# Layer 0's mixer context on one core: ScalarE's loop over 25 pairs written out

## The chip, the cores and the metric

The kernel runs on one core of a Trainium2 chip. The metric is the device time of one execution in microseconds (us). Several runs give a median; one further execution is recorded by the hardware profiler, and every row below is from it.

## The reference, cut to what matters

The program is a graph network over 6250 nodes of 256 features. The mixer of layer 0 is four blocks of linear attention and a feed-forward. Of each block the kernel's context stage computes what depends on all nodes at once:

```python
q = jax.nn.softmax(split(x @ Wq) * scale, axis=-1)
k = jax.nn.softmax(split(x @ Wk) * scale, axis=-2)
v = split(x @ Wv)
context = jnp.einsum('bhnd,bhne->bhde', k, v)
out = jnp.einsum('bhnd,bhde->bhne', q, context)
```

The softmax of `k` runs over the nodes, so each column of `x @ Wk` has its maximum over all nodes taken off, is exponentiated, and is divided by its sum over the nodes.

## The kernel before, in words

Nodes are held in 50 tiles of 125 rows (TP), taken in 25 **pairs**. Each stage of the program is a `phase`: its semaphores are cleared by SyncE, all engines meet at a barrier, and each engine then runs its own program (`block.scalar`, `block.tensor` and so on), ordered against the others by semaphores alone.

`pairs(eng, main)` (line 59) runs `main(p, b)` for p = 0 to 24, with b the number of the buffer, 0 or 1. It does so with a loop on the engine (line 74) of 12 turns, each of which holds two pairs, and one pair written out behind it (line 77). In the loop p is a value in a register; in the pair behind it, a plain number.

`mixer0` (line 339) calls `mixer0_context` three times in a loop over the layers (named ctx in the trace) and once more behind it (ctx0e): four passes. In each pass:

- VectorE first makes `krow`, the maximum of each column, with some help from TensorE (lines 420 to 434, 474 to 483). Then for each pair it subtracts it from the keys, `ks = K - krow` (L438), and normalises the first tile of nodes of the pair into `n` (L441).
- ScalarE makes `ek`, the exponential of `ks` (L467), and normalises the second tile of the pair into `n` with Identity, a scale and a bias (L468).
- TensorE accumulates `ek` transposed times `n` over all nodes in two banks of `psC` (L499): 4 matmuls of 257 columns a pair, which the trace shows as 8, since each is in 32 bit floats. The last column of `n` is 1 and gives the sums.
- SyncE loads the weights of the coming stages (L415); GpSimd does nothing.

`ks`, `ek` and `n` have two buffers each. Which engine waits for which is all in a few lines:

```python
# VectorE, sub
v.wait_ge(s["exp"], p + 1)      # ks free; then L438
v.wait_ge(s["used"], p + 1)     # n free; then L441
# ScalarE, exp
act.wait_ge(s["ks"], p + 1)
act.wait_ge(s["used"], p + 1)   # ek and n free; then L467, L468
# TensorE, gather: then L499, which counts up used
pe.wait_ge(s["exp"], p + 3)
pe.wait_ge(s["n0"], p + 1)
pe.wait_ge(s["n1"], p + 1)
```

`exp` and `used` start at 2, so that `used` at p + 1 means that the matmuls of pair p - 2 are done. Behind the pairs, VectorE and TensorE turn the sums into the matrix `Cp` for the next stage (L445 to L460, L508 to L520). ScalarE's table loads are not in the source: they are put in automatically ahead of functions that need them, and stand in the trace under the line of that function.

The stages around the context (`mixer0_rounds`, named first, both and last) and the last stage of the program (`slice_out`, slout) are not touched.

Of the kernel before, what the change touches and what calls it, by code (L numbers as in the profile page):

```python
# [24 lines left out]
PAIRS = NT // 2  # L25
# [33 lines left out]
def pairs(eng, main, ahead=None, early=None):  # L59

    def turn(p, u):
        if early and not (isinstance(p, int) and p + 2 >= PAIRS):
            early(p + 2, u)
        if ahead and not (isinstance(p, int) and p + 1 >= PAIRS):
            ahead(p + 1, 1 - u)
        main(p, u)

    if early:
        early(0, 0)
        early(1, 1)  # L70
    if ahead:
        ahead(0, 0)
    looped = PAIRS - 1 if not early else PAIRS - 3
    with eng.Fori(0, looped // 2) as j:
        for u in range(2):
            turn(2 * j + u, u)
    for p in range(looped, PAIRS):
        turn(p, p % 2)
# [56 lines left out]
def tile_of(T, q):  # L135

    return T[:, bass.ds(q, 1), :].rearrange("p a b -> p (a b)")
# [257 lines left out]
def mixer0_context(nc, G, M, l, more):  # L395
# [5 lines left out]
    with phase(nc, "ctx0" if more else "ctx0e", sems) as (block, s, sb, ps):  # L401
# [9 lines left out]
        @block.sync  # L411
        def _(sp):
            loads = ff_loads(A, M, l) + (qkv_loads(A, M, l + 1) if more else [])
            for dst, src in loads:
                sp.dma_start(dst, src, allow_slow_non_contiguous=True).then_inc(s["weights"], 16)  # L415
            sp.wait_ge(s["weights"], 16 * len(loads))
# [45 lines left out]
        @block.scalar  # L462
        def _(act):
            def exp(p, b):
                act.wait_ge(s["ks"], p + 1)
                act.wait_ge(s["used"], p + 1)
                act.activation(ek[:, b], ks[:, b], ACT.Exp, scale=HEAD ** -0.25).then_inc(s["exp"], 1)  # L467
                act.activation(n[:, b, 1, 0:D], tile_of(X, 2 * p + 1), ACT.Identity, bias=G["shift"][:, bass.ds(2 * p + 1, 1)],  # L468
                               scale=G["rstd"][:, bass.ds(2 * p + 1, 1)]).then_inc(s["n1"], 1)
            pairs(act, exp)  # L470

        @block.tensor
        def _(pe):
# [2330 lines left out]
```

## Time and profile before

| | us |
|---|---|
| median of 3 runs | 6980.25 (6977.64 to 6984.86) |
| the profiled execution | 6980.07 |
| its span, first to last instruction | 6978.4 |
| a pass of the context, as window 506 to 582 | 76 |
| L499, first to last matmul of pass 1 (513.53 to 565.15 + 5.45) | 57.1 |

The mean granted TensorE clock is 0.915. A row of the groups reads: line, engine and operation, output and inputs by the program's names, their shapes, count; then the busy time in us and the mean of one in ns; then the idle time of the engine just before these instructions, and what ended most of it. In a timeline the columns are the start in us from the span's start, the duration, the engine, and in brackets the idle time before it with its releaser; neighbouring instructions of a kind are merged (x16). PEld is TensorE's weight load, and an engine's name with a q (ACTq) its sequencer.

### The profile page before, as it was taken

The numbers are of one execution on the slowest core, as the hardware profiler recorded it, in microseconds if no ns is written. First come the engines' busy times: TensorE is split into PE (matmuls) and PEld (weight loads), VectorE is DVE, ScalarE is ACT, GpSimd is POOL, SyncE is SP. The second block draws the span as 40 slices with busy tenths as digits, with TensorE's granted clock in tenths as the row PEclk, the third lists the DMA queues.
The fourth block names the chain that finished last, engine by engine and source line by source line (L and its number), as shares of the span: only waits on it lengthen the run. The fifth ranks groups of instructions, "written<-read, shape, count | busy, mean of one in ns | idle before, by whom it ended". The sixth has DMA issues, their size and how long they took to land. (4 is left out here: it accounts for less than half of the span.)

```text
span 6978.4 us, 116671 instructions
## 1 busy us (share of the span) xinstructions
PE 5356.7 (77%) x22570; PEld 3985.8 (57%) x22571; DVE 3881.0 (56%) x11957; ACT 2028.8 (29%) x4762; POOL 3875.5 (56%) x3584
## 2 busy tenths in 40 slices
PE   0367889789986999889957979777777447778897
PEld 0256777577775777678845758544444223334556
DVE  3364555455553555444444434677777477777563
ACT  0144444444453444533312321222222110000221
POOL 0354777377773777367731000677777328888542
PEclk9888999899998999999988999788888669999998
DMA  4353666356653666356631002799999625553001
GB/s 140 68 109 75 112 117 113 71 107 113 114 101 78 110 118 113 67 100 111 102 101 64 0 11 71 241 313 316 313 311 315 163 65 166 166 164 97 7 0 41
DMA packets 500044, 866.16 MB, mean 124 GB/s; under 512 B 71357, under 2 KB 346196, under 8 KB 499016
## 3 DMA queue, kind: packets, MB, share of 16 engines
q0 software_dynamic: 222912, 450.13, 31.3%
q1 hardware_dynamic: 277032, 414.86, 18.8%
q8 instruction: 43, 0.70, 0.0%
q14 instruction: 57, 0.47, 0.0%
HBM read 579.51 MB, written 285.27 MB: 124 GB/s over the span
## 5 line engine op out<-in xcount | busy, mean ns | idle before, releaser
L2019 POOL DMA_INDIRECT scores_rows<-kv_d,scores_idx x848 | 828.6, 977 | 906.0 <-ACT scores_idx L1201 648.8
L1450 POOL DMA_INDIRECT edge_sums<-both_e_comb,both_e_sidx x600 | 957.7, 1596 | 309.5 <-issue 156.7
L2069 PE MATMUL scores_qe_ps<-Q,scores_hotT 125*128 x1696 | 723.6, 518 | 274.9 <-DVE scores_prod L2082 233.9
L1436 POOL DMA_INDIRECT both_e_rows<-xn_d,both_e_didx x600 | 603.6, 1006 | 525.8 <-DVE both_e_didx L1399 289.2
L1243 POOL TENSOR_TENSOR sum_wr<-sum_rows,MK_SC 128x264 f32<-128x264 f32 x848 | 601.6, 720 | 305.4 <-DMA sum_rows<-v_steps_d 213.1
L1256 PE MATMUL sum_sums_ps<-sum_wr,sum_hot 128*125 128x264 f32 x1696 | 551.3, 423 | 158.4 <-POOL sum_wr L1243 96.9
L2069 PEld LDWEIGHTS scores_qe_ps<-Q,scores_hotT 125*128 125x128 f32 x1696 | 326.5, 240 | 478.3 <-issue 459.5
L816 PE MATMUL both_hid_ps<-both_hbT,m_W 128*128 128x250 f32 x2400 | 569.3, 380 | 6.7 <-ACT both_hbT L724 6.6
L838 PE MATMUL both_ff_ps<-m_W,both_gelu 128*125 128x256 f32 x2400 | 567.3, 379 | 0.4
L1478 PE MATMUL both_e_bank_ps<-both_e_rows,both_e_same 128*128 128x257 f32 x1200 | 382.0, 400 | 175.4 <-ACT both_e_comb L1489 172.5
L1256 PEld LDWEIGHTS sum_sums_ps<-sum_wr,sum_hot 128*125 128x125 f32 x1696 | 252.0, 186 | 457.6 <-POOL sum_wr L1243 362.0
L1489 ACT COPY both_e_comb<-both_e_bank_ps 128x257 f32<-128x257 f32 x600 | 223.2, 372 | 962.6 <-DMA edge_sums<-both_e_comb,both_e_sidx 910.7
L838 PEld LDWEIGHTS both_ff_ps<-m_W,both_gelu 128*125 128x125 f32 x2400 | 450.3, 188 | 68.8 <-ACT both_gelu L748 1.6
L816 PEld LDWEIGHTS both_hid_ps<-both_hbT,m_W 128*128 128x128 f32 x2400 | 450.9, 193 | 63.1 <-ACT both_hbT L724 8.5
L2082 DVE TENSOR_TENSOR scores_prod<-scores_rows,scores_qe_ps 128x256 f32<-128x256 f32 x848 | 355.9, 420 | 172.5 <-DMA scores_rows<-kv_d,scores_idx 130.0
L1269 DVE TENSOR_TENSOR acc<-acc,sum_sums_ps 125x264 f32 x848 | 362.3, 427 | 139.6 <-PE sum_sums_ps L1256 90.0
L2039 ACT COPY scores_hotT<-scores_turned_ps 125x128 f32<-125x128 f32 x848 | 225.6, 266 | 637.9 <-PE scores_qe_ps L2069 628.2
L1478 PEld LDWEIGHTS both_e_bank_ps<-both_e_rows,both_e_same 128*128 128x128 f32 x1200 | 201.8, 189 | 302.5 <-issue 287.7
L2088 DVE TENSOR_REDUCE scores_part<-scores_prod 128x8 f32<-128x256 f32 x848 | 349.4, 412 | 0.1
L1424 DVE TENSOR_TENSOR both_e_sidx<-both_e_tmp,src_all 128x8 int32<-128x8 f32 x75 | 12.6, 168 | 566.6 <-DMA edge_sums<-both_e_comb,both_e_sidx 566.4
L748 ACT ACTIVATE both_gelu<-both_hid_ps,m_b 128x250 f32<-128x250 f32 x600 | 270.8, 472 | 107.6 <-PE both_hid_ps L816 105.2
L2056 PE MATMUL scores_turned_ps<-ident,scores_hot 128*125 128x128 f32 x850 | 289.9, 341 | 9.8 <-DVE scores_hot L1194 9.6
(624 smaller groups left out, 10659.9 us busy)
## 6 DMA issues: line engine op xcount, KB each, us to landing
v_steps_d<-scores_rows SPq DMA_DIRECT2D x212, 528.0 KB
sum_rows<-v_steps_d SPq DMA_DIRECT2D x212, 528.0 KB, 3.5
both_e_srow<-src_tiles SPq DMA_DIRECT2D x75, 512.0 KB, 3.9
both_qin<-q_d SPq DMA_DIRECT2D x75, 250.0 KB
q_d<-both_q SPq DMA_DIRECT2D x75, 250.0 KB
scores_rows<-kv_d,scores_idx POOLq DMA_INDIRECT x848, 5.8
edge_sums<-e_zero POOLq DMA_DIRECT2D x8, 1606.2 KB, 26.2
kv_d<-proj_kv SPq DMA_DIRECT2D x25, 507.8 KB
```

Source lines behind the costliest of these rows:

```text
L816: last = pe.matmul(hid[:, n % 2, 0:PT], M["W1"][:, c, n * 128:(n + 1) * 128], hbT[:, b, c, :], start=(c == 0), stop=(c == HALVES - 1))
L838: last = pe.matmul(bank_ff[0:TP, 0, t * D:(t + 1) * D], gelu[:, n, t * TP:(t + 1) * TP], M["W2"][:, n, :], start=(n == 0), stop=(n == bloc ...
L1243: pool.tensor_tensor(heads(wr[:, slot, :]), heads(rows[:, u // LOAD, u % LOAD, :]), w.unsqueeze(2).to_broadcast([EP, H1, HEAD + 1]), ALU.m ...
L1256: pe.matmul(sums[0:TP, slot, 0:VW], hot[:, u, :], wr[:, slot, :], start=True, stop=True).then_inc(s["summed"], 1)
L1269: v.tensor_tensor(a, a, sums[0:TP, u % SUM_SLOTS, 0:VW], ALU.add).then_inc(s["added"], 1)
L1436: pool.indirect_dma_start(self.rows[:, u, 0:D], None, self.G["xn_d"], bass.IndirectOffsetOnAxis(ap=self.didx[:, b, u:u + 1], axis=0)).then ...
L1450: pool.indirect_dma_start(self.acc[u % REPLICAS], bass.IndirectOffsetOnAxis(ap=self.sidx[:, b, u:u + 1], axis=0), self.comb[:, u % self.sl ...
L1478: pe.matmul(self.bank[:, 0, 0:D + 1], self.same[:, b, u, :], self.rows[:, u, :], start=True, stop=True).then_inc(s["e_mm"], 1)
L2019: pool.indirect_dma_start(rows[:, u, :], None, kv_d, bass.IndirectOffsetOnAxis(ap=idx[:, u // 4, u % 4:u % 4 + 1], axis=0)).then_inc(ring[ ...
L2069: pe.matmul(qe[:, u % 4, 0:D], hotT[:, u % 2, :], tile_of(Q, n[u % 4]), start=True, stop=True).then_inc(s["q_ps"], 1)
L2082: v.tensor_tensor(prod[:, u % 2, :], rows[:, u, 0:D], qe[:, u % 4, 0:D], ALU.mult).then_inc(s["prod"], 1)
L2088: v.tensor_reduce(part[:, u % 4, :], prod[:, u % 2, :].rearrange("p (h e) -> p h e", e=HEAD), X_AXIS, ALU.add).then_inc(s["part"], 1)
```

## The change

ScalarE's part of `mixer0_context` calls `exp` 25 times from Python, with plain numbers for p, in place of `pairs`. The other engines keep their loops. The waits, the activations and their order are the same.

```diff
@@ -467,7 +467,8 @@
                 act.activation(ek[:, b], ks[:, b], ACT.Exp, scale=HEAD ** -0.25).then_inc(s["exp"], 1)
                 act.activation(n[:, b, 1, 0:D], tile_of(X, 2 * p + 1), ACT.Identity, bias=G["shift"][:, bass.ds(2 * p + 1, 1)],
                                scale=G["rstd"][:, bass.ds(2 * p + 1, 1)]).then_inc(s["n1"], 1)
-            pairs(act, exp)
+            for p in range(PAIRS):
+                exp(p, p % 2)
 
         @block.tensor
```

## Rows read from the trace of the kernel before

**Rows 1.** The page: span, then busy time of each engine, its share of the span, instructions.

```profile
span 6978.4 us, 116671 instructions
...
PE 5356.7 (77%) x22570; PEld 3985.8 (57%) x22571; DVE 3881.0 (56%) x11957; ACT 2028.8 (29%) x4762; POOL 3875.5 (56%) x3584
```

**Rows 2.** Groups of instructions in 506 to 582 us, the first pass.

```profile
L499 PE MATMUL ctx_C_ps<-ctx_n,ctx_ek 125*128 125x257 f32 x200 | 47.1, 389 | 9.9 <-ACT ctx_n L468 9.9
...
L467 ACT ACTIVATE ctx_ek<-ctx_ks 125x512 f32<-125x512 f32 x25 | 15.5, 621 | 4.8 <-DVE ctx_ks L438 3.5 <-PE ctx_C_ps L499 1.2
L467 ACT ACT_TABLE_LOAD x12 | 15.4, 1283 | 22.0 <-PE ctx_C_ps L499 14.3 <-PEq L47 7.7
L468 ACT ACTIVATE ctx_n<-X,shift,rstd 125x256 f32 (+1 forms) x25 | 14.6, 586 | 0.0
```

**Rows 3.** Line L467, all passes: duration min/median/max ns, first and last start.

```profile
L467 ACT ACT_TABLE_LOAD  x48: 1283/1283/1283, 507.1 to 2958.3; - x48
```

**Rows 4.** Timeline of TensorE in the context: passes 1 and 2.

```profile
513.53 4.58 PE L499 MATMUL ctx_C_ps<-ctx_n,ctx_ek 125*128 125x257 f32 x16
519.01 3.71 PE L499 MATMUL ctx_C_ps<-ctx_n,ctx_ek 125*128 125x257 f32 x16 [0.90 <-ACT ctx_n L468]
...
565.15 5.45 PE L499 MATMUL ctx_C_ps<-ctx_n,ctx_ek 125*128 125x257 f32 x24 [0.91 <-ACT ctx_n L468]
...
1319.83 3.71 PE L499 MATMUL ctx_C_ps<-ctx_n,ctx_ek 125*128 125x257 f32 x16 [0.66 <-DVE ctx_n L441]
```

**Rows 5.** Timeline of all engines, one steady turn of pass 1.

```profile
521.06 1.28 ACT L467 ACT_TABLE_LOAD   x1 [1.19 <-PE ctx_C_ps L499]
521.14 0.41 DVE L441 TENSOR_SCALAR ctx_n<-X,rstd,shift 125x256 f32 x1 [1.67 <-PE ctx_C_ps L499]
521.47 0.68 DVE L438 TENSOR_TENSOR ctx_ks<-m_K,ctx_krow 125x512 f32<-125x512 f32 x1
522.36 0.63 ACT L467 ACTIVATE ctx_ek<-ctx_ks 125x512 f32<-125x512 f32 x1
...
522.89 0.59 ACT L468 ACTIVATE ctx_n<-X,shift,rstd 125x256 f32 x1
...
523.62 3.71 PE L499 MATMUL ctx_C_ps<-ctx_n,ctx_ek 125*128 125x257 f32 x16 [0.91 <-ACT ctx_n L468]
```

**Rows 6.** The same timeline at the start and at the tail pair of pass 1.

```profile
507.07 1.28 ACT L467 ACT_TABLE_LOAD   x1 [7.65 <-PEq L47]
...
511.87 0.63 ACT L467 ACTIVATE ctx_ek<-ctx_ks 125x512 f32<-125x512 f32 x1 [3.52 <-DVE ctx_ks L438]
...
567.23 0.63 ACT L467 ACTIVATE ctx_ek<-ctx_ks 125x512 f32<-125x512 f32 x1 [1.20 <-PE ctx_C_ps L499]
567.76 0.59 ACT L468 ACTIVATE ctx_n<-X,shift,rstd 125x256 f32<-125x256 f32 x1
```

**Rows 7.** Timeline of TensorE in the last stage, three pairs.

```profile
6883.32 1.02 PE L2771 MATMUL slout_psT_ps<-ident,slout_wc 125*128 125x125 f32 x8
...
6887.64 1.02 PE L2771 MATMUL slout_psT_ps<-ident,slout_wc 125*128 125x125 f32 x8
...
6891.95 1.02 PE L2771 MATMUL slout_psT_ps<-ident,slout_wc 125*128 125x125 f32 x8
```

**Rows 8.** Windows: length, busy per engine, PEclk, DMA share, GB/s.

```profile
506.00:512.00 6.00, 3.58 (x15) 3.19 (x16) 3.14 (x10) 1.41 (x2) 0.00 (x0) 0.50 0.59 188
512.00:518.00 6.00, 6.00 (x20) 4.68 (x19) 2.70 (x6) 3.55 (x6) 0.00 (x0) 0.72 0.93 245
...
524.00:530.00 6.00, 5.09 (x24) 4.17 (x23) 2.21 (x5) 3.90 (x6) 0.00 (x0) 1.00 0.00 0
...
6871.00:6957.00 86.00, 86.00 (x480) 76.00 (x479) 30.02 (x40) 21.08 (x40) 28.61 (x21) 1.00 0.20 59
```

**Rows 9.** Timeline at the passage into pass 2, and the page's queue of instructions.

```profile
1306.94 0.43 DVE L420 TENSOR_TENSOR ctx_krow<-m_kmax 125x256 f32<-125x256 f32 x1 [8.90 <-PEq L47]
...
q8 instruction: 43, 0.70, 0.0%
```

## The prediction, made before the change was run

> **What bounds the kernel now.** I read the page first: the profiled execution spans 6978.4 us, and no engine is busy for more than 77% of it [rows 1]. The kernel is a row of stages with a barrier between them, so the stage that the edit touches has to be read alone. The edit is in the context of layer 0's mixer, which runs four times. The groups of instructions of its first pass [rows 2] show what to look at: in 76 us TensorE's accumulating matmuls (L499) are busy 47.1 us and wait 9.9 us for ScalarE's normalised tile (L468), while ScalarE is busy 15.5 us with 25 exponentials, 14.6 us with 25 normalised tiles and 15.4 us with **12 table loads** of 1283 ns. Over all four passes there are 48 [rows 3], so one load for each turn of the loop, which takes two pairs. The pair written out behind the loop has none: in the timeline of the tail its exponential starts at 567.23 with no load ahead of it, 1.20 us after the engine fell idle [rows 6].
>
> TensorE's timeline gives the rhythm [rows 4]: 3.71 us busy with 16 matmuls (two pairs), 0.90 us idle, a period of (565.15 − 519.01) / 10 = 4.614 us. Every pass has it; of the second its first steady row stands there too. The steady turn shows why [rows 5]. ScalarE may overwrite a buffer only after the matmuls of the pair two back have read it; that release ends ScalarE's idling at 521.06. Then the load runs 521.06 to 522.34, the exponential starts at 522.36, the tile runs 522.89 to 523.48, and TensorE starts at 523.62, though it was free from 522.72. The two buffers don't help, because the load lies between the release and the exponential. The second exponential of the turn needs no load and holds nobody up. So in this stage the chain that ends last is release, load, exponential, tile, matmul.
>
> **The change, part by part.** Removed: the loop on ScalarE, with its branch and register arithmetic, and, if a row written out is treated as the tail pair is, every load but the first of a pass, 11 × 4 = 44. Added: code, and no arithmetic or wait; each pair keeps its two waits and two activations. Nothing moves to another engine and no DMA is issued; SyncE's loads of weights stand in their own queue. The first load of a pass stays and costs nothing: it begins at 507.07, and the first exponential waits for VectorE until 511.87 [rows 6].
>
> What is late next: without the load the exponential starts at the release, 521.06 in place of 522.36. The tail pair shows this case. Its exponential starts 567.23 − 565.15 = 2.08 us after the matmuls of pair 22 began, the tile ends 0.53 + 0.59 us later, and a matmul follows 0.14 us behind a tile (523.62 − 523.48): 3.34 us. TensorE takes longer for the two pairs between. The 24 matmuls of the last three pairs take 5.45 us without a gap [rows 4], so a fed pair takes 5.45 − 3.71 = 1.74 us, two 3.48 us. The weights' load has to begin ahead of the first matmul, so the true slack is between nothing and 0.14 us; that pair 24 followed seamlessly in this trace is the evidence that it suffices. **TensorE becomes the bound.** VectorE doesn't: its two operations [rows 5] cost 0.69 + 0.41 us of each 1.74 us, and its tile too starts at the release. That TensorE and VectorE still have their loops costs nothing where TensorE is fed: in the last stage a fed TensorE repeats every 6887.64 − 6883.32 = 4.32 and 6891.95 − 6887.64 = 4.31 us, in turn and between turns alike [rows 7].
>
> The sum: each turn goes from 4.614 to 3.48 us, which saves 1.134: the idle 0.905, and 0.23 of ending and refilling the pipe. Eleven turns begin behind a load, 12.5 us a pass. In the second pass the first gap is 0.66 and not 0.90 [rows 4], so 12.2 there. 3 × 12.47 + 12.24 = 49.7 us. The naive count, 44 loads × 1.283 = 56.5 us, is more than TensorE can give back. The first two pairs of a pass run slower (4.58 us in place of 3.71, with a granted clock of 0.50 and then 0.72 [rows 8], that is, TensorE for a part at 1.2 GHz); they come ahead of the first removed load and don't change. Steady turns run at 1.00, and so does the fed stretch in the last stage [rows 8], 86 us busy of 86; so I expect no loss of clock. After the context comes a barrier, POOL is idle throughout, and DMA is quiet long before (0 GB/s from 524 [rows 8]): nothing gives the time back.
>
> The profiled execution took 6980.07 us, 1.7 us more than its span: 6980.07 − 49.7 = 6930.4. It stands 0.18 us below the median of the runs, 6980.25, so **6930.5 us**.
>
> The price of a load itself, by the trace: 1283 ns, with the exponential 0.01 us behind it [rows 5]. The Trainium skill (ScalarE: Activation LUTs, "What ACT_TABLE_LOAD costs") adds a drain of some 1380 ns to the same 1283 ns for a switch of sets. By it 44 loads would be an estimated 117 us and the time 6863. The first figure agrees with the row; no drain is to be seen in [rows 5], where the engine had idled 1.19 us before the load.
>
> **Bounds of what the trace doesn't show.** A written-out pair inside a fed row is seen once a pass only. If ScalarE's chain just misses, TensorE stops and refills each turn: the period is 3.71 and not 3.48, the saving 0.905 × 44 = 39.8, the time 6940. On the good side nothing beats a fed TensorE; the 2.6 us by which the fastest run lies under the median, and a few tenths of us a pass if the clock rises earlier, make some 5 us. Code that is met for the first time costs between nothing, as in the tail pair [rows 6], and one passage between two stages, 8.9 us of VectorE's time [rows 9], for each pass; I take nothing, by the tail pair, which is the same code, and leave the other end to (c).
>
> **Rivals.** (a) *ScalarE's chain stays the bound.* For: the slack is thin, and the second pair of a turn has never been seen right behind a fed first one. Against: the seamless pair 24, and rows 5, where each link is measured. From 6940 (above) to 6960, if half of the 0.905 stays (0.45 × 44 = 20 us saved).
> (b) *The change doesn't do what it says: a load stands ahead of each of the 25 exponentials.* Then ScalarE takes 1.28 + 0.53 + 0.59 = 2.40 us a pair where a pair now takes 4.614 / 2 = 2.31; 0.09 × 24 × 4 = 9 us more, 6989. Against: the tail pair, and two exponentials of a turn that share one load.
> (c) *Slower: ScalarE starves for code.* The row of 25 pairs is met once a pass, where the loop's body was used 12 times. The dearest passage into new code in the trace is the one between stages, 8.9 us of VectorE's time, which holds semaphores and a barrier too [rows 9]. From more than 12.5 / 8.9 = 1.4 such stops a pass the edit loses; with two it is 4 × (17.8 − 12.5) = 21 us slower, 7001. Against: the queue of instructions moved 0.70 MB in 43 packets in the whole execution [rows 9], 16 KB each, less than one for each of the 48 turns, for all engines together. By the Trainium skill (Advanced Engine Details and Errata, "ISA Cache") a line of code is 16 KB or 256 instructions, and an engine such as this one holds two; that would be about one line more a pass.
>
> **Chances.** Forecast 0.85, with its own range 6925 to 6936; (a) 0.09; (b) 0.02; (c) 0.02; 0.02 for a gain that another stage takes back in part, as by another clock. A measurement here tells some 0.2%, 14 us, from no change. The forecast, (a) and most of the rest are faster by more: 0.96. (b) is within: 0.02. (c) is slower: 0.02. The range reaches from 6925 over the first half of (a), 6944.
>
> **What would show it.** Of the profile after: 4 table loads at L467 in place of 48; L499 in one run of 200 matmuls a pass, 45 us from first to last in place of 57 to 58; no wait of TensorE on L468 beyond the first pairs; ScalarE idle some 0.6 us a pair behind L499; 43 packets of code, or up to 4 more. The prediction is wrong if loads remain (b), if TensorE still idles before each even pair (a), or if ScalarE has gaps that no semaphore ends (c).

## The result, and the profile after

| | before | changed |
|---|---|---|
| median | 6980.95 us (4 runs, 6977.64 to 6984.86) | 6927.11 us (4 runs, 6913.06 to 6940.23) |
| ratio | | 0.9922, 95% interval 0.9902 to 0.9943 |
| profiled execution, span | 6980.07, 6978.4 us | 6913.06, 6911.4 us |

The changed kernel is 54 us faster by the medians. It was timed twice more: 6934.34 us, ratio 0.9933 (0.9919 to 0.9947), and 6926.88 us, ratio 0.9925 (0.9912 to 0.9939). The three measurements give 54, 48 and 51 us, so some 50 us are well founded. The profiled execution, 67 us under its counterpart, is the quickest of all those runs, and its whole difference is not the edit's.

The page of the changed kernel: span, busy time of each engine, and the two queues of instructions.

```profile
span 6911.4 us, 116239 instructions
...
PE 5329.5 (77%) x22570; PEld 3980.3 (58%) x22571; DVE 3882.2 (56%) x11957; ACT 1973.3 (29%) x4718; POOL 3865.6 (56%) x3584
...
q8 instruction: 43, 0.70, 0.0%
q14 instruction: 69, 0.56, 0.0%
```

ScalarE has 44 instructions fewer that count as busy and is busy 55.5 us less, near 44 × 1.283 = 56.5; all other engines have as many instructions as they had [rows 1]. Line L467 says which ones went (against [rows 3]), and the groups of the first pass show the wait that went with them (against [rows 2]); TensorE's line is now L500.

```profile
L467 ACT ACT_TABLE_LOAD  x4: 1283/1283/1283, 497.4 to 2848.7; - x4
```

```profile
L500 PE MATMUL ctx_C_ps<-ctx_n,ctx_ek 125*128 125x257 f32 x200 | 44.7, 386 | 0.0
...
L467 ACT ACTIVATE ctx_ek<-ctx_ks 125x512 f32<-125x512 f32 x25 | 15.7, 630 | 19.8 <-PE ctx_C_ps L500 16.2 <-DVE ctx_ks L438 3.7
L468 ACT ACTIVATE ctx_n<-X,shift,rstd 125x256 f32<-125x256 f32 x25 | 14.7, 586 | 0.0
```

TensorE no longer waits for L468 at all; ScalarE waits 16.2 us for TensorE. Its timeline in that pass, against [rows 4], is one run of 200 matmuls:

```profile
504.00 44.73 PE L500 MATMUL ctx_C_ps<-ctx_n,ctx_ek 125*128 125x257 f32 x200
549.99 0.66 PE L509 MATMUL ctx_A_ps<-ident,ctx_mean 128*128 128x128 f32 x4 [1.26 <-DVE ctx_mean L448]
551.50 1.16 PE L517 MATMUL ctx_B_ps<-ctx_meanT,ctx_gWv 128*128 128x128 f32 x8 [0.85 <-DVE ctx_meanT L452]
553.43 1.13 PE L521 MATMUL ctx_E_ps<-m_Wo,ctx_mixT 128*128 128x256 f32 x4 [0.78 <-DVE ctx_mixT L456]
```

And two pairs of its steady stretch on ScalarE and VectorE, against [rows 5]:

```profile
521.05 0.63 ACT L467 ACTIVATE ctx_ek<-ctx_ks 125x512 f32<-125x512 f32 x1 [0.61 <-PE ctx_C_ps L500]
521.12 0.41 DVE L441 TENSOR_SCALAR ctx_n<-X,rstd,shift 125x256 f32 x1 [0.53 <-PE ctx_C_ps L500]
...
521.58 0.59 ACT L468 ACTIVATE ctx_n<-X,shift,rstd 125x256 f32<-125x256 f32 x1
522.78 0.63 ACT L467 ACTIVATE ctx_ek<-ctx_ks 125x512 f32<-125x512 f32 x1 [0.61 <-PE ctx_C_ps L500]
...
524.52 0.63 ACT L467 ACTIVATE ctx_ek<-ctx_ks 125x512 f32<-125x512 f32 x1 [0.61 <-PE ctx_C_ps L500]
```

The exponential now follows the release every 1.73 to 1.74 us, with 0.61 us of idle before each; two pairs take 524.52 − 521.05 = 3.47 us where they took 4.614.

**Where the 67 us of the two traces are.** From the first accumulating matmul to the last, the four passes took 57.1, 57.9, 57.8 and 57.6 us, in sum 230.3, and take 44.7, 44.7, 45.2 and 45.0, in sum 179.6: 50.7 us. From the first instruction of the context to the first of the next stage the four passes give 53.1. The other 2.4 lie behind the pairs: of the four passes of before one has there the short durations of the matmul groups L517 and L521 above (1.16 and 1.13 us), of the changed kernel's three do; in the first pass of before they took 2.04 and 2.08 us. The rest lies outside the context and is scatter: the first pass began 9.5 us sooner (7.9 of them before the stage of the schedules), and later stages differ by up to 5 us by both signs.

### The profile page after: what moved, and what is told of

It reads as the page before. It is cut to its first block and busy times, and to the rows that moved or that the text cites. A ratio compares the mean times of both kernels' runs of the same rounds, so it can differ in the third digit from the quotient of the medians.

```text
span 6911.4 us, 116239 instructions
## 1 busy us (share of the span) xinstructions
PE 5329.5 (77%) x22570; PEld 3980.3 (58%) x22571; DVE 3882.2 (56%) x11957; ACT 1973.3 (29%) x4718; POOL 3865.6 (56%) x3584
## 5 line engine op out<-in xcount | busy, mean ns | idle before, releaser
L2070 PE MATMUL scores_qe_ps<-Q,scores_hotT 125*128 x1696 | 709.5, 509 | 286.8 <-DVE scores_prod L2083 234.5
L1490 ACT COPY both_e_comb<-both_e_bank_ps 128x257 f32<-128x257 f32 x600 | 222.8, 371 | 964.5 <-DMA edge_sums<-both_e_comb,both_e_sidx 913.9
```

Source lines behind the costliest of these rows:

```text
L2070: pe.matmul(qe[:, u % 4, 0:D], hotT[:, u % 2, :], tile_of(Q, n[u % 4]), start=True, stop=True).then_inc(s["q_ps"], 1)
```

## The experiments

Each ratio is against the kernel before, timed beside the run on the same chip; its medians there were 6976.7 to 6986.8 us. The diffs show the lines that matter; declarations of tiles and semaphores are left out. The passes are those of the profiled execution, from the first accumulating matmul to the last.

**The changed kernel again** (no edit).

> The changed kernel once more, for a better ratio and for where its runs spread. My theory (44 table loads gone from the chain release, load, exponential, tile, matmul; TensorE fed): 50 us under before, and in each of the four passes the accumulating matmuls take 45 us from first to last in place of 57 to 58. If a good part of the first measured gain of 54 us was chance in other stages, the stages outside the context differ from before by both signs and the ratio comes to 0.9928; if the change does more than that, a stage outside the passes is shorter each time.

6934.34 us, ratio 0.9933 (0.9919 to 0.9947). The passes: 44.3, 45.5, 45.3 and 44.6 us. The stages outside differ by both signs. The gain in the passes is the same as in the first trace, and the time is, if anything, nearer to −48 than to −54.

**The loads without the loop: a primed loop.** ScalarE keeps `pairs`, and one exponential of one column runs ahead of it.

```diff
+            act.activation(prime[:], G["ones"][:, 0:1], ACT.Exp)
             pairs(act, exp)
```

> ScalarE's loop of 12 turns stays, with its branch and register arithmetic; one exponential of a single column ahead of the loop, whose load is then not repeated in the turns. My theory: the loop costs nothing, the loads cost all; 4 loads at the head of the passes, time as the changed kernel, 50 us under before (ratio 0.9928). Rival (the loop's turn, its branch and the arithmetic delay ScalarE): the time stays within 15 us of before although the loads are gone. Half and half would be 25 us.

6929.94 us, ratio 0.9924 (0.9911 to 0.9938). 44 loads are gone and passes take 44.3, 44.6, 45.1 and 45.1 us. ScalarE's timeline in the first pass:

```profile
524.19 0.63 ACT L468 ACTIVATE ctx_ek<-ctx_ks 125x512 f32<-125x512 f32 x1 [0.61 <-PE ctx_C_ps L501]
...
525.93 0.63 ACT L468 ACTIVATE ctx_ek<-ctx_ks 125x512 f32<-125x512 f32 x1 [0.61 <-PE ctx_C_ps L501]
...
527.66 0.63 ACT L468 ACTIVATE ctx_ek<-ctx_ks 125x512 f32<-125x512 f32 x1 [0.61 <-PE ctx_C_ps L501]
```

It is the rhythm of the written-out kernel to 0.01 us. The loop itself, its branch and its registers cost nothing here; **the loads were the whole effect**. How they come to stand in the loop is my reading of where they stand, not something tested by itself: a load is put at the head of the loop's body where the loop can be entered with another table, and where both ways in have the exponential's table it isn't. In each turn but the first, the load thus brought in the table that was active already: primed, the same two activations run through the loop without one.

**Half the loads: four pairs a turn.**

```diff
-            pairs(act, exp)
+            with act.Fori(0, 6) as j:
+                for u in range(4):
+                    exp(4 * j + u, u % 2)
+            exp(PAIRS - 1, 0)
```

> ScalarE's loop takes four pairs in a turn, 6 turns and one pair behind; so 6 loads a pass in place of 12, of which 5 lie in the chain. My theory: each load taken out gives 1.134 us back, 6 x 4 = 24 of them: 27 us under before, ratio 0.9961; TensorE idles 0.9 us once in four pairs, and is fed between. Rival (TensorE, once behind, catches up or the loss is spread over pairs): another number than 27, near 0 or near 50.

6948.48 us, ratio 0.9947 (0.9934 to 0.9961), 34 us by the medians. The passes are the finer measure: 50.3, 50.8, 50.9 and 50.4, in sum 202.4, 27.9 under before against the 27 expected. TensorE idled 5 times a pass, 4.5 us in all, and stood still nowhere between: the price is one of each load, and additive.

```profile
502.42 8.16 PE L502 MATMUL ctx_C_ps<-ctx_n,ctx_ek 125*128 125x257 f32 x32
511.49 7.18 PE L502 MATMUL ctx_C_ps<-ctx_n,ctx_ek 125*128 125x257 f32 x32 [0.91 <-ACT ctx_n L468]
519.58 7.18 PE L502 MATMUL ctx_C_ps<-ctx_n,ctx_ek 125*128 125x257 f32 x32 [0.90 <-ACT ctx_n L468]
```

**Three buffers, the loads kept.** Turns of three pairs, so 8 loads a pass, and `ks`, `ek` and `n` with a third buffer; the semaphores `exp` and `used` start at 3.

```diff
-        ks, ek = sb("ks", [TP, 2, 2, D]), sb("ek", [TP, 2, 2, D])
-        n = sb("n", [TP, 2, 2, D + 1])
+        ks, ek = sb("ks", [TP, 3, 2, D]), sb("ek", [TP, 3, 2, D])
+        n = sb("n", [TP, 3, 2, D + 1])
```

> The loop and its loads stay (turns of three pairs, 8 loads a pass), but ks, ek and n have three buffers in place of two, on all three engines. My theory: the load costs because it lies between the release of a buffer and its refill; with a third buffer ScalarE has 1.74 us more for it, which covers 1.28: TensorE is fed in spite of 8 loads, 50 us under before (ratio 0.9928). Rival (a load costs its 1.28 us on ScalarE wherever it stands, or stops more than ScalarE): only the loads that are fewer come back, 4 x 4 x 1.134 = 18 us, ratio 0.9974.

6926.95 us, ratio 0.9917 (0.9903 to 0.9930), although 32 loads stand in the passes (203 in the trace against 175 of the changed kernel). Passes: 45.1, 45.2, 45.2 and 44.4 us, without an idle time of TensorE.

```profile
524.23 9.96 PE L505 MATMUL ctx_C_ps<-ctx_n,ctx_ek 125*128 125x257 f32 x38
...
532.97 1.28 ACT L473 ACT_TABLE_LOAD   x1 [0.60 <-PE ctx_C_ps L505]
```

A load as long as before, and TensorE runs through it. So a load costs by its place, between the release of the only free buffer and its refill.

**Two loads a turn.** Before's loop with a Gelu of one column at the head of each turn, behind the release.

```diff
+                act.wait_ge(s["used"], p + 1)
+                act.wait_ge(s["gap"], p)
+                act.activation(gap[:], G["ones"][:, 0:1], ACT.Gelu).then_inc(s["gap"], 2)
```

> Before's loop, with a Gelu of one column at the head of each turn, behind the same release; so two loads of 1283 ns a turn in place of one. My theory: both lie in the chain, and a turn takes 1.28 us and the Gelu's some 0.2 us more: 44 x 1.5 = 66 us over before, ratio 1.0095; TensorE idles 2.4 us a turn. Rival (the second load hides in slack, or a load costs other than its duration): under 20 us over before, or, with a drain of another 1.4 us for each switch, some 190 us over before.

7081.44 us, ratio 1.0135 (1.0111 to 1.0159): 95 us over before and not 66. The passes took 326.9 us in sum, 96.6 over before. Timelines of ScalarE and TensorE:

```profile
523.62 1.28 ACT L475 ACT_TABLE_LOAD   x1 [1.18 <-issue]
...
524.91 0.20 ACT L475 ACTIVATE ctx_gap<-ones 128x1 f32<-128x1 f32 x1
525.13 1.28 ACT L468 ACT_TABLE_LOAD   x1
...
526.43 0.63 ACT L468 ACTIVATE ctx_ek<-ctx_ks 125x512 f32<-125x512 f32 x1
```

```profile
521.57 3.71 PE L509 MATMUL ctx_C_ps<-ctx_n,ctx_ek 125*128 125x257 f32 x16 [2.41 <-ACT ctx_n L469]
527.69 5.39 PE L509 MATMUL ctx_C_ps<-ctx_n,ctx_ek 125*128 125x257 f32 x16 [2.41 <-ACT ctx_n L469]
535.50 3.71 PE L509 MATMUL ctx_C_ps<-ctx_n,ctx_ek 125*128 125x257 f32 x16 [2.41 <-ACT ctx_n L469]
```

The added idle is as expected: 2.41 us, and a turn of 527.69 − 521.57 = 6.12 = 4.614 + 1.51. But other turns take 535.50 − 527.69 = 7.81 us, since the same 16 matmuls took 5.39 us. The granted clock (in a window's row the figure behind the busy times, POOL's being the last of them) says why:

```profile
527.70:531.10 3.40, 3.40 (x8) 2.76 (x9) 0.20 (x1) 0.86 (x2) 0.00 (x0) 0.50 0.00 0
531.10:541.30 10.20, 5.70 (x25) 4.30 (x24) 3.71 (x8) 8.62 (x12) 0.00 (x0) 1.00 0.00 0
```

TensorE, idle for 2.41 us of each turn, was granted 1.2 GHz in such stretches. The theory had the chain right and missed this second cost. The rows also settle the price of a change of tables: 1283 ns and 0.01 to 0.02 us until the next activation, here between two really different tables. The Trainium skill (ScalarE: Activation LUTs, "What ACT_TABLE_LOAD costs") adds some 1380 ns of drain to each switch to a different set. By it a turn, with two such switches, would have grown by an estimated 1.51 + 2 × 1.38 = 4.3 us; it grew by 1.51, and no run here shows the drain.

**The same with TensorE's idle time filled**: 4 matmuls of zeros into a spare bank (8 in the trace) at the head of each turn's first pair. Their result is not used.

```diff
             def gather(p, b):
+                for _ in range(4 if b == 0 else 0):
+                    pe.matmul(psF[:, 0, 0:D + 1], G["zeros"][:, 0:128], G["zeros"][:], start=True, stop=True)
```

> The kernel with two loads a turn, and on TensorE 4 idle matmuls (8 in the trace, zeros into a spare bank, 1.74 us) at the head of each turn's first pair, where it idled 2.4 us. My theory of the 95 us that the two loads cost in place of 66: TensorE, idle for 2.4 us of each turn, was granted the low clock for stretches of 3.4 us in which its matmuls took 5.2 to 5.4 us in place of 3.7. Then filling the idle time keeps the clock at 1.00, each turn takes 6.12 us, and the whole is 66 us over before, 7050, some 30 us faster than the two loads without the matmuls. Rival (the longer turns have another cause): no faster than the two loads, or slower by the matmuls.

7073.31 us, ratio 1.0134 (1.0113 to 1.0155). In the passes the theory holds: from 524 to 590 us the granted clock is 1.00, and every turn takes 6.12 us.

```profile
524.95 3.71 PE L511 MATMUL ctx_C_ps<-ctx_n,ctx_ek 125*128 125x257 f32 x16 [0.67 <-ACT ctx_n L469]
528.50 1.90 PE L504 MATMUL ctx_F_ps<-zeros 128*128 128x257 f32 x8
531.07 3.71 PE L511 MATMUL ctx_C_ps<-ctx_n,ctx_ek 125*128 125x257 f32 x16 [0.67 <-ACT ctx_n L469]
```

```profile
524.00:590.00 66.00, 58.59 (x260) 48.15 (x259) 22.29 (x42) 51.96 (x76) 0.00 (x0) 1.00 0.00 0
```

The passes take 298.0 us in sum, 67.7 over before and near the 66 of the chain. The four contexts, up to the next stage, take 378.0 us against 396.9 without the filling and 299.8 before; the matmuls ahead of the first pair (3.4 us at the low clock) and behind the loop take back a part. The whole time, expected at 7050 us, didn't show this: its ratio is that of the unfilled kernel, and this profiled execution is 30 us longer outside the contexts than that of the unfilled one, 8 us of it in the stage behind the first context. That the clock falls because of the idle time is shown by the rows; that filling pays in the whole time is not, and why the other stages were longer stays open.

**The slack of the chain: a copy between exponential and tile**, of 8 columns and of 256, in the changed kernel.

```diff
+                act.wait_ge(s["gap"], p)
+                act.copy(gap[:, 0:8], G["ones"][0:TP, 0:8]).then_inc(s["gap"], 1)
```

> The changed kernel with a copy of 8 columns on ScalarE between exponential and tile of each pair, some 0.1 to 0.2 us more in the chain. My theory: the chain has a slack of up to 0.14 us against TensorE's 3.48 us for two pairs, so this costs nothing or a few us against the changed kernel (passes of 45 to 47 us); TensorE shows first short idles ahead of L499. Rival (ample slack, TensorE is the bound by far): not measurable, no idle at all.

> The same with a copy of 256 columns, some 0.3 us more in the chain. My theory: the chain takes 3.34 + 0.3 = 3.64 us against 3.48, so TensorE idles ahead of every other pair or of each, and a pass takes 2 to 5 us more, 8 to 20 us in all over the changed kernel. Rival (ample slack, up to ScalarE's idle time of 0.6 us a pair): nothing, since ScalarE is busy for less than TensorE's 1.74 us a pair even so.

Short: 6941.25 us, ratio 0.9925 (0.9902 to 0.9948), passes in sum 180.4 us against 179.6. Long: 6963.24 us, ratio 0.9955 (0.9940 to 0.9971), passes in sum 188.7. The short copy made the chain 0.09 us longer (the tile starts 0.62 us behind the exponential and not 0.53) and TensorE stayed fed; the short idles that I expected did not show.

```profile
526.23 0.63 ACT L468 ACTIVATE ctx_ek<-ctx_ks 125x512 f32<-125x512 f32 x1 [0.52 <-PE ctx_C_ps L503]
...
526.85 0.60 ACT L471 ACTIVATE ctx_n<-X,shift,rstd 125x256 f32<-125x256 f32 x1
```

The long one makes it 0.30 longer, and two pairs take 531.54 − 527.90 = 3.64 us:

```profile
527.90 0.63 ACT L468 ACTIVATE ctx_ek<-ctx_ks 125x512 f32<-125x512 f32 x1 [0.31 <-PE ctx_C_ps L503]
...
528.44 0.39 ACT L470 COPY ctx_gap<-X 125x256 f32<-125x256 f32 x1
...
528.73 0.60 ACT L471 ACTIVATE ctx_n<-X,shift,rstd 125x256 f32<-125x256 f32 x1
...
531.54 0.63 ACT L468 ACTIVATE ctx_ek<-ctx_ks 125x512 f32<-125x512 f32 x1 [0.31 <-PE ctx_C_ps L503]
```

That is 3.34 + 0.30, the chain worked out ahead of the change, and 12 × 4 × 0.16 = 8 of the 9 us in the passes. It does not show as idle time of TensorE, as I had expected, but in matmuls that follow each other more slowly: of gaps over 0.15 us there is at most one a pass, 0.22 us. ScalarE still idled 0.31 us or more a pair: idle time is no slack. By the medians the long copy cost 22 us against the short one, of which the passes explain 8. In the two traces another 5 lie in the contexts outside the passes; the rest stays open.

**VectorE's and TensorE's pairs written out too** (`for p in range(PAIRS)` in place of `pairs`).

> The changed kernel with VectorE's and TensorE's 25 pairs written out too, so that three engines meet their code once a pass. My theory: TensorE is fed already, its loop's turn is hidden, so nothing is left to gain: passes of 45 us, the time of the changed kernel within 5 us; more packets of code than the 12 that the first edit added. Rival (c) of the prediction at three times its dose (an engine starves for code): gaps ahead of L499 that no semaphore ends, passes over 46 us. Rival (the turns on VectorE or TensorE still cost): passes under 44 us.

6921.62 us, ratio 0.9924 (0.9909 to 0.9939); passes 44.4, 44.7, 45.3 and 44.5 us, no idle. Nothing more to gain, and no engine starved, though the queues of instructions moved 50 and 71 packets in place of 43 and 69.

**A primed loop in the stage called first**, in the changed kernel.

```diff
             if not has_ff:
                 act.wait_ge(s["weights"], 16 * 8)
+                act.activation(idle[:], G["ones"][:, 0:1], ACT.Exp)
             rounds(act, body)
```

> The changed kernel, and an exponential of one column ahead of ScalarE's loop in the stage called first, which has a load in each of its 10 turns: 9 loads fewer. There ScalarE waits for others. My theory: a load off the chain is worth nothing: the stage keeps its length within its scatter, 231 to 245 us over the runs so far, and the time is that of the changed kernel. Rival (each load is worth its 1.28 us): 11.5 us faster, below what this measurement tells for sure, but the turns of that stage would be shorter one by one in the timeline.

6906.71 us, ratio 0.9905 (0.9889 to 0.9920), 15 us under the all-written kernel beside it on the same chip. My theory falls: the stage took 222.8 us. Line L753 of the changed kernel, then of this one; the last two figures are the first and the last start:

```profile
L753 ACT ACTIVATE first_q<-first_q x25: 629/630/631, 299.1 to 489.3; 125x512 f32<-125x512 f32 x25
```

```profile
L753 ACT ACTIVATE first_q<-first_q x25: 629/630/630, 297.2 to 478.4; 125x512 f32<-125x512 f32 x25
```

190.2 us have become 181.2, for 9 loads. Before, ScalarE is busy for 41% of that stage (73.88 of 180 us), and I took that for slack. A timeline of before shows the load with no idle time on either side: the exponential behind it was ready, and so all that is queued behind moves by it:

```profile
390.61 1.01 ACT L724 ACTIVATE first_hcT<-first_psT_ps,m_cols 128x250 f32<-128x250 f32 x2 [1.47 <-PE first_psT_ps L788]
391.64 1.28 ACT L752 ACT_TABLE_LOAD   x1
392.93 0.63 ACT L752 ACTIVATE first_q<-first_q 125x512 f32<-125x512 f32 x1
393.47 0.36 ACT L1489 COPY first_e_comb<-first_e_bank_ps 128x257 f32<-128x257 f32 x1
```

How much of the 9 us is ScalarE's is not settled, because TensorE's clock differs too. Windows of that stretch, the changed kernel and then this one, whose granted clocks are 0.92 and 0.94:

```profile
299.00:489.00 190.00, 132.91 (x562) 105.86 (x562) 128.11 (x375) 77.78 (x148) 116.31 (x86) 0.92 0.57 105
```

```profile
297.00:479.00 182.00, 128.34 (x562) 102.12 (x562) 129.73 (x380) 66.47 (x140) 115.84 (x86) 0.94 0.57 111
```

**Both loops primed, nothing written out**, and the changed kernel beside it on the same chip.

> Before's loops everywhere, with one exponential of a column ahead of ScalarE's loop in the stage called first and in each context; nothing is written out. It tests whether the 15 us by which the written-out kernel with a primed first stage lay under its like (6906.7 against 6921.6, same chip) are the 9 loads of that stage. If they are (9 x 1.28 = 11.5 us at most, as the 181 us from first to last exponential of that stage against 188 to 193 suggest): first exponential to last in the stage first again near 181 us, and about 10 us under the changed kernel in this call, ratio to before 0.991. If it was scatter: 188 us or more there, and no difference from the changed kernel. The context's passes are 45 us by either.

> The changed kernel once more, as the measure for the run beside it on the same chip: 50 us under before (ratio 0.9928), 188 to 193 us from first to last exponential of the stage first, 45 us a pass of the context.

6909.80 us, ratio 0.9900 (0.9885 to 0.9915), against 6926.88 us, ratio 0.9925. In the stage first 180.5 us from first exponential to last, at a granted clock of 0.94. Without the priming the twelve other traces have 187.6 us (at 0.93, the primed loop) to 202.1 (at 0.89, the long copy); the changed kernel beside it took 199.2, where I expected 188 to 193. So both primed kernels lie under all twelve, by 6 us and more, and the effect is seen twice. Its size is open: the 17 us between the two medians are more than 9 × 1.28 = 11.5, and the length of this stage goes with the clock, the longer the lower. The kernel keeps all of before's loops, has two activations more in its source, and beats the changed kernel.

## Why the prediction came out, step by step

- **What bounds the stage**: right. Load and only load stood between release and exponential; the primed loop and the three buffers show it from two sides.
- **44 loads go**: right, 48 became 4, and 219 in the whole program 175.
- **TensorE becomes the bound, at 1.74 us a pair**: right, 3.47 us for two. The passes gave back 50.7 us against 49.7 in the sum. The 1.0 more is nearly all in the second pass, which gave 13.2 us against 12.2: there TensorE was granted 1.2 GHz for the first 4.0 us of the matmuls before and for 2.3 after. A term that was left out is behind the pairs, some 2 us: matmuls there ran at the higher clock in more passes. For an earlier rise of the clock I had put a few tenths a pass.
- **The slack**: computed as 0.14 at most. A chain 0.09 us longer cost nothing, one 0.30 longer cost 0.16 for two pairs, and 0.30 − 0.16 = 0.14.
- **The loops on VectorE and TensorE cost nothing**: right, by the kernel with all written out.
- **The added code**: free in time, but the row I named for it was the wrong one. I expected up to 4 packets more beside the 43 of one queue. That queue kept its 43, and the other one, which I hadn't looked at, went from 57 (`q14 instruction: 57, 0.47, 0.0%`) to 69, 8 KB each, some three a pass. The Trainium skill's line of 16 KB (Advanced Engine Details and Errata, "ISA Cache") led me to one a pass. With the primed loop the 57 stayed.
- **Rivals**: (a) to (c) did not come; (a) came about on purpose with the long copy.
- **The price of a load**: beside its sum the prediction set 117 us for the 44 loads, by the drain that the Trainium skill (ScalarE: Activation LUTs, "What ACT_TABLE_LOAD costs") gives for a switch to a different set. It did not apply: these 44 loads brought in the table that was active, and the added two real switches a turn showed no drain either.
- **Scatter**: the runs of the changed kernel spread over 27 us, those of before over 7, though over 13 to 27 in the later measurements. I had put 5 us either way for it. That the three medians, 6926.9 to 6934.3, lay inside the narrow range is in part luck; the 50.7 us of the passes are not.

## What to carry to other kernels

Count the table loads in a profile against the turns of ScalarE's loops. In the two loops here that had one a turn and use one table, an activation of the loop's own function ahead of the loop removed them from all turns, without writing anything out. Price a load by what lies between a release and its refill, not by the engine's busy share: the same 1283 ns cost 1.134 us behind two buffers, nothing behind three, and some 0.7 us, by the nearest trace (6.4 / 9, what TensorE's clock adds included), in a stage where ScalarE was busy for 41%. What can be gained ends where the next engine is fed.

## What the runs showed of the hardware that was not expected

- **Idle time of TensorE costs twice.** With 0.9 us idle in 4.6 the granted clock stayed at 1.00 (2.4 GHz) [rows 8]; with 2.41 us in 6.12 it fell to 0.50 (1.2 GHz) in every second or third turn, and 16 matmuls took 5.2 to 5.4 us in place of 3.7. That added about 30 us (96.6 − 66 in the passes) to the 66 that the chain explains. With the idle time filled by idle matmuls to 0.67 us the clock stayed at 1.00.
- **A change of tables takes 1283 ns and nothing to speak of besides**, between Gelu's and Exp's tables as well.
